# A Mamba block between two coupling networks: Softplus by ScalarE's own function, layer 1 as a plain float32 matmul, six states of 16 weighed by GpSimd

## The edit

- Layer 1 takes the float32 weight and the float32 state as they are, in two matmuls for each product in place of six float32r passes. The split tensors go, with the roundings on VectorE and the subtractions on GpSimd. TensorE waits for the state itself.
- Delta is ScalarE's Softplus over all four channel blocks at once, behind an Identity with the bias. Relu, Abs, Exp, Identity and Ln go, so do the four corrections on VectorE and two of three operations for each pair of channel blocks on GpSimd. Both dx products are made ahead of the segment, at units 26 and 28.
- GpSimd weighs the states 0, 2, 5, 7, 10 and 12, and TensorE adds these three units behind their scans (four before). Some entries of the tables move.

```diff
-            def round_state(*job):
-                cs = split_columns(job)
-                ...
-                nc.vector.tensor_copy(state_hi[:, :, cs], state[:, :, cs]).then_inc(rounded, 1)
...
-        @block.gpsimd
-        def _(pool):
-            for n, job in enumerate(SPLITS):
-                cs = split_columns(job)
-                pool.wait_ge(rounded, n + 1)
-                nc.gpsimd.tensor_tensor(state_lo[:, :, cs], state[:, :, cs], state_hi[:, :, cs].bitcast(F32),
-                                        ALU.subtract).then_inc(split, 1)
...
-                job = ("in", b, 2 * h + 1) if cycle(s) == 0 else ("update", s - 2, h)
-                pe.wait_ge(split, SPLITS.index(job) + 1)
+                if cycle(s) == 0:
+                    wait_read(pe, ("in", b, 2 * h + 1))
+                else:
+                    pe.wait_ge(updated, updates(s - 2, h))
                 cs = slice(b * SEQ + h * BANK, b * SEQ + (h + 1) * BANK)
-                passes = [(k, wt, st) for k in range(KD)
-                          for wt, st in ((w1_lo, state_hi), (w1_hi, state_lo), (w1_hi, state_hi))]
-                for n, (k, wt, st) in enumerate(passes):
-                    last = nc.tensor.matmul(bank[h * 2 + m][:, :], wt[:, k, m * P:(m + 1) * P], st[:, k, cs],
-                                            start=n == 0, stop=n == len(passes) - 1)
+                for k in range(KD):
+                    last = nc.tensor.matmul(bank[h * 2 + m][:, :], w(w256, W256, "w1", k)[:, m * P:(m + 1) * P],
+                                            state[:, k, cs], start=k == 0, stop=k == KD - 1)
...
-    POOL_N = (0, 3, 6, 9, 12)
+    POOL_N = (0, 2, 5, 7, 10, 12)
...
-    ADD_LAG = 4
+    ADD_LAG = 3
...
-        "skip": ((13, 13), (14, 14), (23, 23), (25, 25)),
-        "dt": ((15,), (17,), (19,), (21,)),
+        "skip": ((9, 9), (10, 10), (19, 19), (20, 20)),
+        "dt": ((15,), (16,), (17,), (18,)),
...
-        "tanh_s": (15, 16, 25, 27),
-        "size": (17, 19, 21, 23),
-        "exp": (18, 20, 22, 24),
-        "ln": (26,),
+        "tanh_s": (12, 12, 21, 22),
+        "step": (17, 18, 19, 20),
+        "softplus": (23,),
         "conv": (6, 7, 8, 9),
-        "gate": (14, 15, 25, 27),
-        "corr": (18, 20, 22, 24),
+        "gate": (12, 12, 20, 21),
         "finish": (1, 17),
-        "log1p": (28, 2),
-        "softplus": (29, 4),
-        "dx": (30, 6),
+        "dx": (26, 28),
...
-                for c in due(k, "size"):
+                for c in due(k, "step"):
                     b = work_there((i, "dt", c))
-                    nc.scalar.activation(delta[:, ph, c, :], b, ACT.Relu, bias=col("dt_b", c))
-                    nc.scalar.activation(b, b, ACT.Abs, bias=col("dt_b", c)).then_inc(S["size"], 1)
-                for c in due(k, "exp"):
-                    ...
-                    nc.scalar.activation(b, b, ACT.Exp, scale=-1.0).then_inc(S["e"], 1)
-                    ...
-                    nc.scalar.activation(tmp_u[:, c], b, ACT.Identity, bias=one[:, 0:1]).then_inc(S["u1"], 1)
-                if due(k, "ln"):
-                    act.wait_ge(S["corr"], (p + 1) * KE)
-                    nc.scalar.activation(tmp_u[:, :], tmp_u[:, :], ACT.Ln).then_inc(S["ln"], 1)
+                    nc.scalar.activation(delta[:, ph, c, :], b, ACT.Identity, bias=col("dt_b", c)).then_inc(S["step"], 1)
+                if due(k, "softplus"):
+                    act.wait_ge(S["step"], (p + 1) * KE)
+                    nc.scalar.activation(delta[:, ph], delta[:, ph], ACT.Softplus).then_inc(S["delta"], 1)
...
-            def softplus(p, g, k):
+            def take_in(p, g):
                 cs = slice(2 * g, 2 * g + 2)
-                ...
-                    nc.gpsimd.tensor_tensor(dx[:, ph, cs], tmp_u[:, cs], dx[:, ph, cs], ALU.subtract)\
-                ...
-                    nc.gpsimd.tensor_tensor(delta[:, ph, cs], delta[:, ph, cs], dx[:, ph, cs], ALU.add)\
-                ...
-                    nc.gpsimd.tensor_tensor(dx[:, ph, cs], delta[:, ph, cs], x[:, ph, cs], ALU.mult)\
+                pool.wait_ge(S["delta"], p + 1)
+                nc.gpsimd.tensor_tensor(dx[:, p % 2, cs], delta[:, p % 2, cs], x[:, p % 2, cs], ALU.mult)\
+                    .then_inc(S[f"dx{g}"], 1)
...
-            def round_off(i, c):
-                p = i + 1
-                dve.wait_ge(S["u1"], p * KE + c + 1)
-                nc.vector.scalar_tensor_tensor(dx[:, p % 2, c, :], tmp_u[:, c, :], -1.0, bank_of((i, "dt", c)),
-                                               ALU.add, ALU.subtract).then_inc(S["corr"], 1)
```

More of the change, by code:

```diff
@@ L119, in ffn @@
         state = sb("state", [P, KD, BATCH * SEQ])
[L120 to L123, removed]
         total = sb("total", [P, KD, BATCH])
@@ L145, in ffn @@
         updated, stored = sem("updated"), sem("stored")
-        w1_split, rounded, split = sem("w1_split"), sem("rounded"), sem("split")
         block = ctx.enter_context(nc.Block())
@@ L292, in measure @@
                     nc.vector.bn_aggr(moments[:, t, :], stats[:, t, :])
[L294 to L301, removed]
             moments_of((0,))
-            if load_sem is None:
-                split_w1()
             invert((0,))
@@ L308, in _ @@
                 normalise(0, t)
[L309 to L312, removed]
             moments_of((1,))
@@ L319, in _ @@
             normalise(1, 3)
-            for t in range(4):
-                round_state("in", 1, t)
+            if load_sem is not None:
+                dve.wait_ge(load_sem["weights"], 48)
             nc.vector.tensor_scalar(half_b4[:, 0:1], w(w128, W128, "b4"), 0.5, None, ALU.mult)
@@ L342, in _ @@
                         update(s - 1, h)
[L343 to L347, removed]
                 if s == 1:
@@ L461, in _ @@
                 pe.wait_ge(load_sem["weights"], 48)
-            pe.wait_ge(w1_split, 2)
             for s in range(STEPS):
@@ L732, in released @@
         return {"turn": ("xn", 2 * p + c + 1), "out": ("out_there", 2 * (i - 1) + c + 1), "in": ("conv", KE * p + c + 1),
-                "xproj": ("proj", p + 1), "dt": ("corr", KE * p + c + 1), "skip": ("gated", KE * i + c + 1)}[kind]
+                "xproj": ("proj", p + 1), "dt": ("step", KE * p + c + 1), "skip": ("gated", KE * i + c + 1)}[kind]
     with ExitStack() as ctx:
@@ L751, in mamba @@
         diag_d = sb("diag_d", [P, KE, P])
-        one = sb("one", [P, 1])
         conv = sb("conv", [P, KE, TAPS + 1])
@@ L758, in mamba @@
         proj = sb("proj", [XROWS, BANK])
-        tmp_u = sb("tmp_u", [P, KE, BANK])
+        tmp_u = sb("tmp_u", [P, 2, BANK])
         delta = sb("delta", [P, 2, KE, BANK])
@@ L778, in mamba @@
             "xn_tok", "xn", "z", "work_done", "acc", "taps", "spill_part", "spill", "conv", "x",
-            "proj", "bc_stored", "tanh_s", "gated", "size", "e", "u1", "corr", "ln",
-            "log1p0", "log1p1", "delta0", "delta1", "dx0", "dx1",
+            "proj", "bc_stored", "tanh_s", "gated", "step", "delta", "dx0", "dx1",
             "brow0", "brow1", "brow2", "crow0", "crow1", "crow2",
@@ L839, in decay @@
                 if n == 0 and j == 0:
-                    act.wait_ge(S[f"delta{c // 2}"], i + 1)
+                    act.wait_ge(S["delta"], i + 1)
                 if K >= 2 and by_pool(K - 2):
@@ L876, in prepare @@
                 for g in due(k, "xn_tok"):
-                    if g == 0 and p > 0:
-                        act.wait_ge(S["log1p0"], p)
                     if g == 0 and p == 0:
@@ L912, in prepare @@
                     nc.scalar.activation(proj[:, :], b[0:XROWS, :], ACT.Copy).then_inc(S["proj"], 1)
-                for c in due(k, "size"):
+                for c in due(k, "step"):
                     b = work_there((i, "dt", c))
-                    nc.scalar.activation(delta[:, ph, c, :], b, ACT.Relu, bias=col("dt_b", c))
-                    nc.scalar.activation(b, b, ACT.Abs, bias=col("dt_b", c)).then_inc(S["size"], 1)
-                for c in due(k, "exp"):
-                    b = bank_of((i, "dt", c))
-                    act.wait_ge(S["size"], p * KE + c + 1)
-                    nc.scalar.activation(b, b, ACT.Exp, scale=-1.0).then_inc(S["e"], 1)
-                    act.wait_ge(S["e"], p * KE + c + 1)
-                    if c == 2 and p > 0:
-                        act.wait_ge(S["log1p1"], p)
-                    nc.scalar.activation(tmp_u[:, c], b, ACT.Identity, bias=one[:, 0:1]).then_inc(S["u1"], 1)
-                if due(k, "ln"):
-                    act.wait_ge(S["corr"], (p + 1) * KE)
-                    nc.scalar.activation(tmp_u[:, :], tmp_u[:, :], ACT.Ln).then_inc(S["ln"], 1)
+                    nc.scalar.activation(delta[:, ph, c, :], b, ACT.Identity, bias=col("dt_b", c)).then_inc(S["step"], 1)
+                if due(k, "softplus"):
+                    act.wait_ge(S["step"], (p + 1) * KE)
+                    nc.scalar.activation(delta[:, ph], delta[:, ph], ACT.Softplus).then_inc(S["delta"], 1)
```

(27 more changed lines are left out.)

## What the kernel has to compute

```python
def ffn(x):                       # three cycles on the normalised x
    gf = global_net(x.mean(axis=1, keepdims=True))
    out = x
    for _ in range(3):
        h = gelu(out @ w1 + b1)   # layer 1, 256 -> 256
        h = gelu(h @ w2 + b2)     # 256 -> 128
        h = gelu(h @ w3 + b3)     # 128 -> 64
        tf = sigmoid(h @ w4 + b4)
        coupling = 0.1 + adaptive_range * (0.7 * gf + 0.3 * tf - 0.5) * 2.0
        out = out + coupling * twist(out)
    return out

def mamba(resid):                 # E = 512 channels, N = 16 states
    xn = rmsnorm(resid) * norm_w
    skip, x = xn @ skip_w.T, xn @ in_w.T
    x = silu(conv_b + causal_conv4(x, conv_w))
    delta = softplus((x @ wd1.T) @ wd2.T + wd2_b)
    Bm, Cm, A = x @ wB.T, x @ wC.T, -exp(A_log)
    # over the tokens, for every channel e and state n
    h = exp(delta * A) * h + (delta * x) * Bm
    y = sum_n(h * Cm) + W_D * x
    return resid + (y * silu(skip)) @ out_w.T
```

## Baseline

| | |
|---|---|
| profiled execution: time, span | 1464.46 us, 1462.6 us |
| PE busy over the span | 1139.3 us (78%) |
| DVE busy | 1288.6 us (88%) |
| ACT busy | 794.8 us (54%) |
| POOL busy | 1033.1 us (71%) |
| 440 to 880 us (Mamba): DVE, POOL, PE, ACT busy | 420.62, 404.12, 351.82, 279.49 of 440 us |
| 60 to 180 us (first networks): PE, DVE, ACT, POOL busy | 109.63, 100.31, 54.88, 40.44 of 120 us |
| 1290 to 1380 us (second networks): PE, DVE, ACT, POOL busy | 80.45, 81.06, 44.06, 28.90 of 90 us |
| granted TensorE clock in these three stretches | 0.93, 0.95, 0.94 of full speed |

### Profiler output for the unedited kernel

How to read it: one execution, slowest core, us unless ns; L and a number is a source line. 1 busy time by engine, 2 the same in 40 slices (tenths; PEclk the granted TensorE clock), 3 DMA queues, 4 the chain that set the end, 5 groups by cost and what they waited for, 6 DMA issues and landing times. The chain is left out here.

```text
span 1462.6 us, 11575 instructions
## 1 busy us (share of the span) xinstructions
PE 1139.3 (78%) x3072; PEld 540.5 (37%) x3072; DVE 1288.6 (88%) x1761; ACT 794.8 (54%) x1364; POOL 1033.1 (71%) x470
## 2 busy tenths in 40 slices
PE   2989975369787777877979778796886777697996
PEld 2555542123242243333324324232432322454643
DVE  5797895389989999998998999999899899799777
ACT  1544434766646756765566675566576334254443
POOL 1242320598998899899799899989989998234131
PEclk8999996699999998989899898899999999899998
DMA  5000000244434434433444443444343453000001
GB/s 187 0 1 0 0 1 0 103 144 144 148 119 139 144 115 164 147 125 124 135 144 144 146 144 116 144 146 144 116 145 144 144 172 101 1 1 1 29 29 58
DMA packets 46945, 146.53 MB, mean 100 GB/s; under 512 B 4448, under 2 KB 13280, under 8 KB 46880
## 3 DMA queue, kind: packets, MB, share of 16 engines
q1 hardware_dynamic: 46384, 144.96, 29.4%
q10 hardware_dynamic: 496, 0.82, 0.2%
HBM read 141.05 MB, written 4.72 MB: 100 GB/s over the span
## 5 line engine op out<-in xcount | busy, mean ns | idle before, releaser
L968 POOL TENSOR_TENSOR m_u<-m_dx,m_brow 128x1024 f32<-128x1024 f32 x256 | 597.8, 2355 | 18.5 <-DVE m_a_bank L1064 18.4
L1219 PE MATMUL m_y_bank<-m_hc,ident 128*128 128x512 f32 x704 | 379.1, 670 | 170.2 <-DVE m_hc L1076 170.0
L847 ACT ACTIVATE m_a_bank<-m_delta,m_negA 128x512 f32<-128x512 f32 x512 | 334.1, 683 | 167.3 <-DVE m_hc L1076 125.6
L188 POOL TENSOR_TENSOR f_state_lo<-f_state,f_state_hi 128x512 fp32r<-128x512 f32 (+1 forms) x64 | 122.5, 1926 | 249.3 <-DVE f_state_hi L202 249.3
L1219 PEld LDWEIGHTS m_y_bank<-m_hc,ident 128*128 128x128 f32 x704 | 138.1, 211 | 403.6 <-DVE m_hc L1076 272.2
L1064 DVE TENSOR_TENSOR_SCAN m_a_bank<-m_a_bank,m_carry,m_u 128x512 f32<-128x512 f32 x176 | 216.0, 1272 | 10.5 <-POOL m_u L968 9.5
L1076 DVE TENSOR_TENSOR m_hc<-m_a_bank,m_crow 128x512 f32<-128x512 f32 x352 | 223.1, 675 | 0.0
L980 POOL TENSOR_TENSOR m_hc_pool<-m_hid,m_crow 128x1024 f32<-128x1024 f32 x80 | 188.4, 2354 | 44.0 <-DVE m_hid L1064 44.0
L1064 DVE TENSOR_TENSOR_SCAN m_a_bank<-m_a_bank,m_u 128x512 f32<-128x512 f32 x176 | 205.4, 1213 | 11.3 <-POOL m_u L968 10.1
L1219 PE MATMUL m_y_bank<-m_hc_pool,ident 128*128 128x512 f32 x320 | 151.7, 596 | 0.4 <-POOL m_hc_pool L980 0.4
L496 ACT ACTIVATE f_h<-f_bank,w 128x512 f32<-128x512 f32 x96 | 66.1, 688 | 91.5 <-PE f_bank L385 91.4
(11 more groups left out here) (131 smaller groups left out, 1573.3 us busy)
## 6 DMA issues: line engine op xcount, KB each, us to landing
m_brow<-bc_rows SPq DMA_DIRECT2D x128, 512.0 KB, 4.8
m_crow<-bc_rows SPq DMA_DIRECT2D x128, 512.0 KB, 4.0
x_tok<-x_in SPq DMA_DIRECT2D x4, 1024.0 KB, 8.5
out<-x_tok SPq DMA_DIRECT2D x3, 1024.0 KB, 4.4
w<-w_in SPq DMA_DIRECT2D x1, 1024.0 KB, 11.5
out<-x_tok SPq DMA_DIRECT2D x2, 512.0 KB, 3.0
w<-w_in SPq DMA_DIRECT2D x1, 750.0 KB, 10.4
w<-w_in ACTq DMA_DIRECT2D x1, 512.0 KB, 5.7
```

Source lines behind the costliest of these rows:

```text
L188: nc.gpsimd.tensor_tensor(state_lo[:, :, cs], state[:, :, cs], state_hi[:, :, cs].bitcast(F32), ALU.subtract).then_inc(split, 1)
L847: nc.scalar.activation(a_bank[K % 2][:, j, :], delta[:, i % 2, c, :], ACT.Exp, scale=negA[:, c, n:n + 1]).then_inc(S["a"], 1)
L968: nc.gpsimd.tensor_tensor(u[:, K % U_RING, :, :], dx[:, i % 2, 2 * q:2 * q + 2, :], brow[:, K // 2 % ROW_RING, K % 2, :].unsqueeze(1).to_b ...
L1219: op = nc.tensor.matmul(y_bank[:, j, :], ident[:, :], source[:, before % ring, j, :], start=False, stop=K % PASS == POOL_N[-1])
```

## Expected

The prediction took VectorE and GpSimd to bound each other in the Mamba block (421 and 404 of 440 us busy). Loop, start and networks summed to 1459 - 32 - 11 + 7 = 1423 us, range 1398 to 1442 us.

## On the chip

The kernel now needs 3.2% less time.

The changed kernel takes 1411.45 us (median of 4 runs, 1410.93 to 1412.84) against 1459.05 us before. The ratio is 0.9676, with a 95% interval of 0.9657 to 0.9695: 47.6 us less. The profiled execution has a span of 1409.5 us, against 1462.6 us.

A forecast was written before the change was run, and what follows sets the result against it.

The forecast's parts named there:

- The start: Ahead of the Mamba block's first unit: 21.8 us from first Relu to first drive become about 11, giving 11 us.
- The loop: Mamba loop: VectorE and GpSimd both about 5 us shorter per segment of some 121 us, 4 let through: 32 us.
- the 40 us of work that the prediction counted: VectorE in the Mamba loop: weighings lost, 20 us, and four corrections lost in each of 8 segments, 21 us.
- The prediction's way to a slower kernel: GpSimd's late weighings hold up TensorE's sums, loop gains nothing, saturated networks cost 40 us: 1488 us; chance of slower 0.05.
- The networks: Both networks together: dearer product against vanishing stall, TensorE nearly 100% busy, shorter starts included: 7 us slower.
- a dearer product: Networks, TensorE: two plain float32 matmuls 1.72 to 1.91 us against 1.40 for six passes; 30 to 50 us over 96.
- a stall: Networks: VectorE's multiply takes 2.72 us while GpSimd subtracts, neighbours 0.6 to 0.7; 2 us per step goes.

## Review

### Why the prediction was right, and which two of its steps missed

The forecast was 1423 us with a range of 1398 to 1442 us, and the kernel took 1411.45 us, 47.6 us less than before. The direction and the range held. That the total came within 12 us of the forecast was in part luck: two steps missed, in opposite directions. By the two traces the Mamba loop came out 13 us longer than forecast and the networks 26 us shorter.

**The main cause of the outcome is the shorter softplus.** The new Mamba block, but with the old five states on GpSimd and its weighed states still added four units behind their scans (a lag of four), put alone into the kernel before, took 1423.45 us, 35.0 us less than the 1458.48 us beside it. The removed operations and their new places in the tables came together in it. The plain layer 1 alone gave 16.1 us. The six states with the lag of three alone cost 14.4 us; beside the other two parts they cost 3.5 us (47.6 against 35.0 + 16.1, if those two add up).

**The start, forecast 11 us shorter: right.** The step was that four Identities, one Softplus and two products replace a chain of 21.8 us between the first operation on delta and the first drive (GpSimd's input to the first scan). It measured 11.2 us, 10.6 us less. Counted from the block's first reciprocal to the first scan, it is 13.0 us.

**The loop, forecast 32 us shorter: a step missed, 18.8 us came.** The step was that VectorE and GpSimd both lose 5 us in each of the 8 segments and 4 of the 5 come through. VectorE did lose the work: 35.8 us of its busy time in the loop. What the step left out is the lag of the sums, which its sum put at nothing, and with it the order of work at the start of a segment. At the one start that was followed in the trace, with the sums three units behind, TensorE stood idle for 4.0 us before the new sum, worked on at half clock (0.50 granted in the 4 us from 496 us), and put one of GpSimd's sums between the two output products; ScalarE waited for these before it made the next decays (the factors that each scan reads). Over the whole loop VectorE waited for the decays 31.4 us, before 5.4. With the lag alone put back to four, the changed kernel took 1387.62 us, and the loop fell by 31.3 us to 916.1 us. That is 50.1 us below the loop of before, more than the 40 us of work that the prediction counted: VectorE had 37.2 us less to do and 12.9 us less of idle time. The lag of three cost 23.8 us by the medians. Six states are worth having at the lag of four: the loop with five states, the new softplus and that lag took 941.1 us, with six 916.1 us. The prediction's way to a slower kernel, that GpSimd's weighings come late and hold up TensorE's sums, did not come about: TensorE waited 3.3 us in all for them, before 0.4 us. That the lag is the cause is shown by putting it back; which of its effects, the gap, the half clock or the order, costs most is open.

**The networks, forecast 7 us longer: a step missed, they came out shorter, by 16.1 us with plain layer 1 alone and by 19.5 us in the traces of the whole change.** The step set a dearer product against a stall and took them for nearly equal. Both halves were seen rightly, and their sizes were off. The dearer product: 1.72 in place of 1.40 us, as read. With plain matmuls and all of the split kept, the kernel took 1472.19 us, 13.7 us more, not the 30 to 50 that the prediction makes of 96 products; parts of its chain still ran through VectorE. The other half: taking away the roundings, GpSimd's subtractions and the wait for them gave 29.8 us (from 1472.19 to 1442.38 us). The prediction priced the stall at 2 us per step, in a multiply. It was in three kinds of VectorE's operations. By the mean durations, against a kernel with the same six passes in which VectorE made the subtractions and GpSimd was silent, the 48 first multiplies took 32 us longer in all (up to 2739 ns in place of 693), the 32 roundings of 512 columns 15 us (up to 2.60 us in place of 0.42), and the 64 normalisings 16 us (up to 2.46 us in place of 0.41): some 63 us of VectorE's time. TensorE did fill up as forecast: 137.5 of 140 us busy from 60 to 200 us, before 127.6.

That GpSimd's activity is what stretches them is shown twice. In the trace of the kernel before, a subtraction lay at 1312.78 us for 2.58 us, and a multiply that began at 1313.19 us took 2.72 us, so that it ended 0.55 us after the subtraction. And in that kernel with the subtractions on VectorE no multiply took more than 695 ns, and the kernel took 1450.46 us, 9.9 us less than before in spite of 61 us of subtractions that VectorE took over. So a part of the networks' gain comes with GpSimd's silence alone, without the plain matmul. The Trainium skill, "SBUF — State Buffer", section "Who interferes with whom", says that VectorE and GpSimd share a pair of ports, that a VectorE instruction with two inputs in SBUF contends with a GpSimd instruction that reads SBUF, and that the loser blocks for the whole instruction. By that rule a multiply of two SBUF tensors waits to the end of the subtraction; the trace agrees, with the 0.55 us above. The weighings in the Mamba loop read one input from PSUM and kept their 0.67 us beside a busy GpSimd, which fits too.

On the price of the product, the Trainium skill, "FP8 and Floating Point Precision", section "TensorE Precision Notes", says that true FP32 takes four passes through the array. By that, as an estimate, a product of layer 1 is eight passes where float32r had six; the trace has 1.72 us against 1.40 us, 0.22 and 0.23 us a pass, and agrees.

### What to carry to other kernels

Price each part of a change by what it moves in the order of work as well as by the work it removes: one number in a schedule, a lag of three in place of four, took back 23.8 of the 54.8 us that the rest of the Mamba change gives beside the plain layer 1 (1442.38 to 1387.62 us). Where an engine in the middle (here ScalarE) serves both a loop and the side work in one order, look at what stands between the loop's operation and the side product that it waits for. And where GpSimd and VectorE read the same memory at the same time, compare the longest with the median duration of one operation before counting GpSimd's work as free: 2739 against 693 ns was the sign here.

### What the runs showed of the hardware that was not expected

- GpSimd's subtraction with two inputs took 2.4 to 2.6 us for 1024 columns, and a multiply of VectorE beside it ended 0.55 us behind it. A rounding of 512 columns took up to 2.60 us and a normalising up to 2.46 us, and with GpSimd silent 0.42 and 0.41 us; the roundings of 1024 columns kept their 0.69 us. The same subtraction on VectorE took 1.23 us.
- Softplus over 128x2048 took 1.91 us, as Ln did before, behind a table load of 1.28 us, and a second load of 1.28 us followed it, before the next exponential.
- After an idle time of 4.0 us in the changed kernel TensorE's next four products took 3.78 us at a granted clock of 0.50 (1.2 GHz); after one of 1.59 us, with the lag of four, the same products took 1.98 us, and the granted clock was 1.00 (2.4 GHz). The Trainium skill, "TensorE: Matmul & The Clock Gate", says in "Why this matters for your kernels" that long idle gaps between bursts of matmuls drop the clock to half; these two places agree. At another place of the changed kernel 2.22 us of idle time were followed by a granted clock of 0.59, over the 4 us from 466 us.
